# Loads and merges moved across the joint between the scatter of expert deltas and the fold of the next layer's weights

## What was changed

It makes these changes of order. Blocks 14 to 17 are loaded ahead of SyncE's wait for the last scatters, and later blocks one turn later. Five merges instead of three stand in front of the tiles, so one of the turns that had two now has one and the last of the middle turns has none. Delta buffers go from six to eight. In a batch VectorE evacuates the first delta ahead of the merged low part, and all four ahead of the centroids'. TensorE reads the expert numbers of a batch into registers a batch ahead. The twelve merges and the three remaining centroid products are placed in other batches, adapters 5 to 7 load between pages of records, and the first pages are shared evenly by two queues. Some semaphores are shared to make room.

```diff
--- before.py
+++ after.py
@@ -59,17 +59,18 @@
 SB = 4
 SLOTS = 80
 NBATCH = SLOTS // SB
-DL = 6
+DL = 8
 PTS = 6
 NMERGE = LB * IDS
 ORDER = (4, 5, 6, 7, 0, 1, 2, 3)
-MERGE_BATCH = [2, 3, 5, 6] + list(range(8, 16))
+MERGE_BATCH = [1, 2, 4, 5, 7, 8] + list(range(10, 16))
 NM2 = len(MERGE_BATCH)
 MC_FIRST = 5
-MC_BATCH = {1: 5, 4: 6, 7: 7}
-RAW_SEM = (0, 1, 2, 3, 0, 2, 3, 2)
+MC_BATCH = {3: 5, 6: 6, 9: 7}
+RAW_AFTER = {1: 5, 3: 6, 5: 7}
 LATE = 3 * PAIRS - 3
-MERGE_TILE = [-1] * 3 + [3 * p for p in range(PAIRS - 1) for _ in range(1 + (p == 5))] + [LATE] * 2 + [NT] * 2
+FRONT = 5
+MERGE_TILE = [-1] * FRONT + [3 * p for p in range(NMERGE - NM2 - FRONT - 4)] + [LATE] * 2 + [NT] * 2
 MERGE_TURN = [None] * NM2 + MERGE_TILE
 assert len(MERGE_TURN) == NMERGE
 IDLE = 8
@@ -283,7 +284,7 @@
         alloc(raws, "two_rows_here", [P, 2 * L])
         cent_raw = wide[0:C, :]
         raws.close()
-        raw = [w_id[:, :, :], raw_a[:, :, :], raw_b[:, :, :], raw_late[:, :, :], w_id[:, :, :], raw_a[:, :, :]]
+        raw = [w_id[:, :, :], raw_a[:, :, :], raw_b[:, :, :], raw_late[:, :, :], mw_f32[0][:, 6, :, :], raw_a[:, :, :]]
         raw += [mw_f32[1][:, e, :, :] for e in (6, 7)]
 
         fold = ExitStack()
@@ -399,14 +400,13 @@
         pr_lo = sem("prepared_lo")
         tb_ev = sem("slot_table_ready")
         tb_ps = sem("slot_rows_in_psum")
-        tb_rdy = sem("slot_rows_ready")
+        tb_rdy = sem("slot_rows_and_zero_rows_ready")
         s_pt = [sem(f"records_loaded_{n}") for n in range(PTS)]
         f_rdy = sem("fill_rows_ready")
         s_fill = sem("records_filled")
         tp_ps = sem("gatedT_in_psum")
         gh_rdy = sem("gatedT_hi")
         gl_rdy = sem("gatedT_lo")
-        gl_zero = sem("gatedT_lo_lower_rows_zero")
         e_ps = sem("expert_in_psum")
         d_ev = sem("delta_ready")
         s_add = [sem(f"delta_added_{n}") for n in range(DL)]
@@ -426,7 +426,6 @@
         mc_ps = sem("merged_c_in_psum")
         mc_hi = sem("merged_c_hi")
         mc_ev = sem("merged_c_ready")
-        s_l1l = sem("ffn_bias_loaded")
         s_l1c = sem("layer1_consts")
         s_xr = [sem(f"base_rows_loaded_{n}") for n in range(XR)]
         s_dr = [sem(f"deltas_loaded_{n}") for n in range(DR)]
@@ -485,8 +484,7 @@
             return wb[0][0:C, :] if e == 0 else bb[0][0:C, :]
 
         def block_turn(m):
-            turn = MERGE_TURN[m - 4]
-            return 0 if turn in (None, -1) else min(turn + 3, NT - 1)
+            return m - NM2 - 6 if m < NM2 + FRONT + 4 else min(MERGE_TURN[m - 4] + 4, NT - 1)
 
         def block_batch(m):
             return PTS - 1 if m < 4 else MERGE_BATCH[m - 4] + 5
@@ -602,17 +600,11 @@
             sp.dma_start(raw[0], cw[0, :, :, :]).then_inc(s_raw[0], 16)
             def load_raw(e):
 
-                sp.dma_start(raw[e], cw[e, :, :, :]).then_inc(s_raw[RAW_SEM[e]], 16)
-
-            for e in (4, 5):
-                sp.wait_ge(ct_mm, e - 3)
-                load_raw(e)
-            sp.wait_ge(b_done, H)
-            sp.wait_ge(ct_mm, 3)
-            sp.wait_ge(x1_st[2], 16 * len(range(2, NG, XB)))
-            load_raw(6)
-            sp.wait_ge(g_rdy, NG)
-            load_raw(7)
+                sp.dma_start(raw[e], cw[e, :, :, :]).then_inc(s_sk[e - GH], 16)
+
+            sp.wait_ge(ct_mm, 1)
+            load_raw(4)
+            sp.wait_ge(ct_mm, 2)
 
             def load_block(m):
 
@@ -622,6 +614,8 @@
                 sp.dma_start(w_blk[m % 2], cw[e, :, :, P * k:P * k + P]
                              ).then_inc(s_raw[m % 2], 16)
 
+            for m in range(2):
+                load_block(m)
             sp.wait_ge(tb_rdy, 2)
             sp.wait_ge(s_fill, 16 + 16 * len(FILLS))
             for n in range(2):
@@ -630,12 +624,12 @@
                 if b >= PTS:
                     for s in range(SB * (b - PTS), SB * (b - PTS) + SB):
                         sp.wait_ge(s_add[s % DL], 16 * (s // DL + 1))
-                for j in range(SB - 1):
+                for j in range(SB - 1 - (b < 2)):
                     load_page(sp, SB * b + j)
-                if b == 1:
-                    sp.wait_ge(ct_mm, MC_FIRST)
-                    for m in range(2):
-                        load_block(m)
+                if b in RAW_AFTER:
+                    if b == 1:
+                        sp.wait_ge(x1_st[2], 16 * len(range(2, NG, XB)))
+                    load_raw(RAW_AFTER[b])
                 for m in range(2, NM2 + 2):
                     if block_batch(m) == b:
                         load_block(m)
@@ -660,6 +654,8 @@
             for n in range(XB):
                 sp.wait_ge(x1_st[n], 16 * len(range(n, NG, XB)))
             parts = [load_base(t) for t in range(3)]
+            for m in range(NM2 + 2, NM2 + 6):
+                load_block(m)
             for n in range(DL):
                 sp.wait_ge(s_add[n], 16 * len(range(n, SLOTS, DL)))
             for t in range(DR):
@@ -678,7 +674,7 @@
                         sp.wait_ge(s_xst[(t - 1) % XR], 16 * ((t - 1) // XR + 1))
                         sp.wait_ge(xd_ps, t)
                     parts.append(load_base(t + XR - 1))
-                for m in range(NM2 + 2, NMERGE):
+                for m in range(NM2 + 6, NMERGE):
                     if block_turn(m) == t:
                         load_block(m)
 
@@ -691,7 +687,7 @@
             for n in range(RB):
                 load_rows(n, n)
             sp.wait_ge(m_ps, LB * IDS)
-            sp.dma_start(b1_bc[:, :], bass.AP(ffn_bias.tensor, 0, [[0, P], [1, L]])).then_inc(s_l1l, 16)
+            sp.dma_start(b1_bc[:, :], bass.AP(ffn_bias.tensor, 0, [[0, P], [1, L]])).then_inc(s_db, 16)
             with sp.Fori(1, NT // RB) as c:
                 for n in range(RB):
                     sp.wait_ge(o_rdy, RB * c + n + 1)
@@ -1018,7 +1014,7 @@
 
             def split_high(m):
 
-                act.wait_ge(s_raw[m % 2], 16 * (m // 2 + 1 + RAW_SEM.count(m % 2)))
+                act.wait_ge(s_raw[m % 2], 16 * (m // 2 + 2))
                 if m >= 2:
                     act.wait_ge(m_ps, m - 1)
                 a.activation(w_sp[m % 2][0][:, :, :], w_blk[m % 2], ACT.Copy).then_inc(cw_hi, 1)
@@ -1052,7 +1048,8 @@
             for n in range(2):
                 act.wait_ge(s_rec[n], 16 * GH * NQ * NG // 2)
             for b in range(4):
-                load_page(act, SB * b + SB - 1)
+                for j in range(SB - 1 - (b < 2), SB):
+                    load_page(act, SB * b + j)
             centroids_high(MC_FIRST - 1)
             gated_high(0)
             for b in range(NBATCH):
@@ -1533,7 +1530,7 @@
                                 ).then_inc(m_lo, 1)
 
             for n in range(2):
-                v.memset(gl[n][R:P, :].bitcast(F32), 0.0).then_inc(gl_zero, 1)
+                v.memset(gl[n][R:P, :].bitcast(F32), 0.0).then_inc(tb_rdy, 1)
             gated_low(0)
             for n in range(XB):
                 dve.wait_ge(x1_st[n], 16 * len(range(n, NG, XB)))
@@ -1543,14 +1540,14 @@
                 if b == 0:
                     for m in range(2):
                         split_low(m)
-                if b in MERGE_BATCH:
-                    merged_low(MERGE_BATCH.index(b))
+                for j in range(SB):
+                    delta_out(SB * b + j)
+                    if b in MERGE_BATCH and j == 0:
+                        merged_low(MERGE_BATCH.index(b))
+                    if b in MERGE_BATCH and j == 1:
+                        split_low(MERGE_BATCH.index(b) + 2)
                 if b in MC_BATCH:
                     centroids_low(MC_BATCH[b])
-                for j in range(SB):
-                    delta_out(SB * b + j)
-                    if b in MERGE_BATCH and j == 1:
-                        split_low(MERGE_BATCH.index(b) + 2)
 
             def x_low(t, n, hi, lo):
 
@@ -1600,10 +1597,10 @@
                 if m + 2 < NMERGE:
                     split_low(m + 2)
 
+            for m in merges_at(-1):
+                merge_out(m)
             dve.wait_ge(s_db, 80)
             v.tensor_copy(onehot, onehot.bitcast(I32)).then_inc(cs_rdy, 1)
-            for m in merges_at(-1):
-                merge_out(m)
             dve.wait_ge(s_l1c, 3)
             dve.wait_ge(cs_rdy, 1)
             v.tensor_scalar(onehot, onehot, cidx[:, 0:1], None, ALU.is_equal).then_inc(cs_rdy, 1)
@@ -1643,7 +1640,7 @@
             dve.wait_ge(rs_ps, 1)
             v.tensor_copy(rowsel[:, :], bb[1][:, :]).then_inc(cs_rdy, 1)
             dve.wait_ge(cs_rdy, 4)
-            dve.wait_ge(s_l1l, 16)
+            dve.wait_ge(s_db, 96)
 
             def select(t, n):
 
@@ -1813,7 +1810,10 @@
 
             def centroids(e, waits=0):
 
-                pe.wait_ge(s_raw[RAW_SEM[e]], 16 * (1 + RAW_SEM[:e].count(RAW_SEM[e])))
+                if e < GH:
+                    pe.wait_ge(s_raw[e], 16)
+                else:
+                    pe.wait_ge(s_sk[e - GH], 16 * NG + 16)
                 if e:
                     pe.wait_ge(ct_ev, e)
```

(21 more changed lines are left out.)

## What the kernel has to compute

```python
def layer0(x):                                   # x: (128, 32, 512)
    y = masked_long_convolution(x)               # by FFT in the reference; Hankel matmuls in the kernel
    base = y @ base_w.T + base_b
    r = y @ A.T                                  # 64 columns
    w, top = top2(softmax(y @ router_w.T))       # of 16 experts
    delta = sum over the 2 chosen e of w_e * (r @ B[e].T)
    return base + 0.5 * delta
x = x + layer0(x)

def layer1(x):
    c = einsum('bsi,boi->bso', x, weight[adapter_ids])      # 8 adapters of 512x512
    dots = softmax(c @ centroids.T / 0.1)                   # 64 clusters
    hits = dots > 0.01
    query_sel, cluster_sel = any(hits, 1), any(hits, 0)
    dense = c @ ffn_weight.T + bias
    return where(query_sel & cluster_sel[assignments], dense, 0)
x = x + layer1(x)
```

## Baseline

| what | value |
|---|---|
| median of three runs | 717.79 us |
| the profiled execution, and its span | 718.96 us, 717.2 us |
| TensorE matmuls busy | 599.7 us (84%) |
| VectorE, GpSimd, ScalarE busy | 443.9, 424.8, 187.0 us |
| chain that ended last, by engine | PE 57%, DVE 13%, POOL 11%, issue 8%, DMA 7% |
| first and last of the 80 scatters issued | 287.0 and 399.7 us |
| first expert matmul | 283.1 us |
| transposition of tile 0 of the next stage | 423.6 us |
| first dense product of the last loop | 577.5 us |

### Its profile

One profiled execution on the slowest core, in us unless ns is written; L12 is line 12 of the kernel. 1 busy time (PEld: TensorE's weight loads), 2 busy tenths in 40 slices (PEclk: granted clock), 3 DMA queues, 4 the chain that ended last, 5 costly groups with the idle time before them and its releaser, 6 DMA issues.

```text
span 717.2 us, 11881 instructions
## 1 busy us (share of the span) xinstructions
PE 599.7 (84%) x3368; PEld 500.5 (70%) x3369; DVE 443.9 (62%) x908; ACT 187.0 (26%) x348; POOL 424.8 (59%) x454
## 2 busy tenths in 40 slices
PE   0349999999999886999986468689787989999993
PEld 0239999999999633666763357678676868888882
DVE  6975577666876743666776053647645646666663
ACT  3102333333222113333341032324313311212110
POOL 5602235655666760666777637784885027777876
PEclk9969999999999997999999768869878989999997
DMA  6756557659885165676786749996996214444431
GB/s 183 159 115 227 146 152 217 180 132 274 260 239 157 35 200 188 201 229 228 259 270 243 261 152 355 369 320 204 362 358 208 88 59 151 159 151 141 157 127 38
DMA packets 93270, 142.61 MB, mean 199 GB/s; under 512 B 29224, under 2 KB 45966, under 8 KB 92194
## 3 DMA queue, kind: packets, MB, share of 16 engines
q1 hardware_dynamic: 77346, 100.59, 47.0%
q0 software_dynamic: 12992, 40.71, 14.7%
q10 hardware_dynamic: 2880, 0.67, 0.5%
HBM read 90.84 MB, written 52.93 MB: 200 GB/s over the span
## 4 chain that ended last, share of the span: by engine, by line
PE 57%; DVE 13%; POOL 11%; issue 8%; DMA 7%; SPq 2%; ACT 1%; POOLq 0%; DVEq 0%
PE acc L1778 15%; PE work L1732 9%; PE acc L1865 8%; PE acc L1980 5%; POOL out_tile L903 4%; POOL expert_deltas_sorted L874 3%; PE bcast L1936 3%; PE bcast L1865 3%; PE work L1911 3%; PE bcast L1980 2%; PE work L1718 2%; DVE x1T_lo L1558 2%; DMA expert_deltas_sorted<-x_group,records_of_slots 2%; PE acc L1889 2%; PE bcast L1824 1%
## 5 line engine op out<-in xcount | busy, mean ns | idle before, releaser
L806 POOL TENSOR_TENSOR yT_lo<-y_masked,yT_hi 128x512 fp32r<-128x512 f32 x32 | 41.7, 1302 | 88.8 <-ACT yT_hi L961 88.8
L1080 ACT ACTIVATE x1T_hi<-work 128x512 fp32r<-128x512 f32 x78 | 46.5, 598 | 157.0 <-PE work L1911 157.0
L841 POOL DMA_INDIRECT gated_by_expert<-records,record_places x64 | 64.5, 1007 | 19.7 <-issue 16.2
L1732 PE MATMUL work<-uT_hi,hankel 128*128 128x512 f32 (+3 forms) x256 | 66.1, 331 | 2.3 <-DMA hankel<-k_rev 2.2
L1558 DVE TENSOR_TENSOR x1T_lo<-work,x1T_hi 128x512 fp32r<-128x512 f32 x78 | 52.5, 683 | 16.5 <-ACT x1T_hi L1080 16.3
L1516 DVE TENSOR_TENSOR x_group<-acc,base_b_bc 128x512 f32<-128x512 f32 x80 | 51.1, 680 | 4.3 <-DMA expert_deltas_sorted<-x_group,ntroids_then_assignments 1.8
L874 POOL DMA_INDIRECT expert_deltas_sorted<-x_group,records_of_slots x32 | 31.9, 995 | 34.2 <-DVE x_group L1516 27.2
L1732 PEld LDWEIGHTS work<-uT_hi,hankel 128*128 128x128 f32 x256 | 46.8, 193 | 5.8 <-DVE uT_lo L1330 2.5
L906 POOL DMA_INDIRECT out_dram<-out_tile,out_row_of_tile x39 | 39.5, 1014 | 15.8 <-POOL out_row_of_tile L895 10.7
L1936 PE MATMUL bcast<-merged_c,x1T_hi 128*128 x156 | 26.7, 297 | 25.7 <-DVE x1T_lo L1558 23.8
L1865 PE MATMUL acc<-ffn_wT_hi,cond_w_hi 128*128 128x512 f32 x80 | 32.8, 548 | 18.4 <-DVE cond_w_lo L1521 15.4
(11 more groups left out here) (338 smaller groups left out, 1510.0 us busy)
## 6 DMA issues: line engine op xcount, KB each, us to landing
hankel<-k_rev SPq DMA_DIRECT2D x32, 512.0 KB, 6.5
merged_w_lo_place<-expert_deltas_sorted SPq DMA_DIRECT2D x19, 512.0 KB, 5.5
x_group<-in_x_dram SPq DMA_DIRECT2D x32, 256.0 KB, 4.3
cond_w<-in_L_cond_weight_dram SPq DMA_DIRECT2D x32, 256.0 KB, 3.7
x_rows<-x_base_sorted SPq DMA_DIRECT2D x27, 256.0 KB, 4.4
x_by_tile<-x_rows SPq DMA_DIRECT2D x27, 256.0 KB, 4.3
cond_w<-x_by_tile SPq DMA_DIRECT2D x27, 256.0 KB, 2.6
two_rows<-expert_deltas_sorted SPq DMA_DIRECT2D x10, 512.0 KB, 5.5
```

The lines of the kernel that those rows point to most:

```text
L841: g.indirect_dma_start(rec_dram, bass.IndirectOffsetOnAxis(ap=place_u[gr % 2][:, m:m + 1], axis=0), both[:, m, :], None, bounds_check=last ...
L1080: a.activation(xts[n][0][:, :, :], wb[n][:, :], ACT.Copy).then_inc(hi, 1)
L1732: last = mm(wb[1][:, P * d:L], sk[i][:, a, cols], uT[h % 2][b][:, 0:LB - d, :].rearrange("p k b -> p (k b)"), start=(d == 0 and a == 0 and ...
```

## On the chip

Run time went up by 0.58%.

The kernel after takes 722.88 us, the median of 33 runs; the kernel before took 718.92 us, the median of 33 runs beside them. The ratio is 1.0058, with a 95% interval of 1.0040 to 1.0076: slower by about 4 us, where 17 us less were forecast. The profiled execution of the kernel after was a slow one, 729.66 us (span 727.9 us) and 6.8 us above its median, so the length of its last stages is also read from the kernels of the experiments, which lie nearer to their medians.

A forecast was written before the change was run, and what follows sets the result against it. Two stages were taken to bound the kernel: the scatters' issue, waiting for deltas, and the joint, where tile 0 waits for block 14. Sum: 717.8 - 6 - 11 = 701 us, between 693 and 710.

The forecast's parts named there:

- the stage of the slots: From 287 to 400 us, GpSimd's 80 scatters waiting for deltas: holes of about 10 to 15 us, 6 us gained together.
- the joint: Last scatter to tile 0: blocks 14 to 17 load while scatters drain, tile 0 starts some 13 us sooner; 11 kept.
- Register reads: TensorE feeding the scatters: weight loads stood 19.4 us behind register reads; early reads share in the 6 us.
- Buffers and order of evacuation: Scatter stage: eight buffers instead of six and evacuation ahead of the merges attack the holes, sharing in the 6 us.
- An earlier start: Before the first batch: fewer pages in SyncE's queue should start the scatter stage 1 to 2 us sooner.
- What an earlier tile 0 is worth: Joint: some 13 us plus two merges leaving the loop, part given back to busy DMA engines and GpSimd; 11 us kept.
- Two merges fewer in the tile stage: Loop's front: two merges of about 3 to 5 us each leave it, counted within the 11 us kept.
- The way to slower: Deltas' 512 KB loads queue behind blocks', loop loses more than joint saves: about 722 us; slower by over 1%, 0.04.

The follow-up runs named there:

- the joint alone: Kernel before with five front merges, blocks 14 to 17 ahead of the last scatters' wait, later blocks a turn later, assignments converted behind front merges: 721.7 us, ratio 1.0025.
- Batches alone: Kernel after with its joint put back as before: three merges in front, no block ahead of the last scatters' wait; 726.0 us, ratio 1.0083.

## Afterwards

### Why the prediction was wrong

The prediction was 701 us, from 6 us gained in the stage of the slots (the expert products and their 80 scatters) and 11 us gained at the joint to the tile stage behind it, and the kernel went from 718.9 to 722.9 us. Both terms failed, the first in sign: the last scatter was issued 5.9 us later instead of 6 us earlier, and the first dot products of tile 0 came 25.9 us behind it instead of 27.8 us, where some 13 us less were expected. The main cause of the slowdown is the stage of the slots: with the changes to the batches alone and the joint left as it was, the kernel took 726.0 us, 0.83% more than before (interval 0.54 to 1.11%), and its last scatter was issued at 407.2 us instead of 399.7 us.

**Register reads.** The prediction counted 19.4 us, during which weight loads stood behind register reads, among the waits that reading a batch ahead would shorten. A weight load that waits is not yet a matmul that waits. The matmuls themselves stood idle for only 4.2 us of it (kernel before, 283 to 395 us):

```profile
PE acc L1889 <- issue: 4.2, 12, 0.8
```

Of that, only 0.2 us lay ahead of 350 us. The rest came later, where GpSimd's row of scatters has a single hole, of 1.1 us, at 377.8 us. Moved into groups of four, the reads, which then start 0.64 us apart at the soonest, left holes of 0.56, 0.79 and 0.82 us in TensorE's work, one just behind the merge that follows each of the three centroid products (the first is put down to a low part of VectorE that came last). There TensorE is the engine that holds up the scatters. With the reads alone put back between the slots, the last scatter came 3.1 us earlier and the kernel took 720.3 us, a ratio to before of 1.0003 against 1.0058. So this one edit carries about half of the stage's 5.9 us. The Trainium skill, "DMA: Bandwidth & Descriptors", section "Latency and other measured facts", lists a floor of about 600 ns for a `tensor_load`. The trace agrees, with 0.64 us from one read to the next in a row, of which the load instruction itself takes 0.30 us.

**Buffers and order of evacuation.** The prediction expected holes in the row of scatters to close with eight buffers and with evacuation ahead of the merges. Twelve slots with a centroid product and two merges among them took 17.9 us before, of which TensorE was busy 17.5 us, at a granted clock of 1.00; GpSimd needs 12 x 1.29 = 15.5 us for them. There TensorE is the limit, and neither buffers nor VectorE's order can close a hole; the order only moved it. Before, the hole stood in front of the first slot of the product's batch (2.36 us beyond the spacing); after, 0.6 to 0.7 us stand there and 2.5 to 2.8 us one batch later. The cycle became 1.1 us longer, from 17.9 to 19.0 us (two successive such holes lie at 313.8 and 331.7 us before, at 315.8 and 334.8 us after), and with the reads put back it was 18.3 and 17.9 us again, so that the reads were what lengthened it. The buffers did what they were meant to do: from 283 to 411 us VectorE's waits for a free one fell from 4.1 to 0.9 us. They were not the limit: with six buffers, the old batches and only the joint changed, these waits were 5.2 us and the last scatter came at 399.9 us. No run changed the buffers or the order of evacuation alone.

**Merges in other batches.** The prediction put nothing down for this. A merge now stands in batch 1. VectorE then has the split of block 2 between the second and the third delta of that batch. Block 2, asked for at 289.0 us behind the pages of six batches and another adapter, took 8.6 us to land, where the kernel before had it 3.5 us after asking, and ScalarE, which splits first, waited for it:

```profile
297.59 0.63 ACT L1020 ACTIVATE cond_w_hi<-cond_w 128x512 fp32r<-128x512 f32 x1 [5.11 <-DMA cond_w<-in_L_cond_weight_dram]
```

The result is a hole of 3.9 to 5.1 us in front of the seventh scatter, in all six kernels with this order, five of which have another of 1.1 to 1.4 us in front of the fifth. In the kernel before and with the joint alone the only hole there was one of 3.7 to 4.3 us in front of the fifth. And the three centroid products, now in batches 3, 6 and 9, all have two merges in front of them, so the third one costs another hole at 353.7 us (2.8 us, and 1.7 us with the reads put back), where the kernel before had its products in batches 1, 4 and 7 and no hole between 331.7 and 377.8 us. That these make up the other half of the loss is read from the traces; no run took them apart.

**An earlier start.** The prediction let the first scatter come 1 to 2 us sooner, with fewer pages in SyncE's queue. It was issued at 287.0 us in both kernels: the first expert matmul came at 284.0 us instead of 283.1 us, and VectorE splits the first two blocks, until 286.0 us in both, ahead of the first delta.

**The joint.** The prediction saw that tile 0 waited for a block load standing behind the first sum and that four blocks were now loaded earlier, and concluded that tile 0 would start 13 us earlier. It counted the blocks that the front merges multiply, 12 to 16, and not those they split: each merge is followed, on ScalarE and VectorE, by the split of the block two further on. Five front merges therefore need blocks up to 18, and block 18 stands behind the first sum, as block 14 did. The wait went from TensorE (15.4 us) to ScalarE (8.2 us), which has tile 0 behind it in its order. With the joint alone, the first dots came 28.0 us behind the last scatter, against 27.8 us before, and the kernel took 721.7 us (ratio 0.9996 to 1.0053). With the split of block 18 moved behind tiles 0 and 1 the same distance fell to 17.7 us, which shows that this wait is what held tile 0. A second cost was new: SyncE's order has the loads of blocks 16 and 17 ahead of the deltas', and block 17 is released by front merge work, so the deltas were asked for 5.5 us behind the last scatter's issue instead of 2.9 us.

**What an earlier tile 0 is worth.** The prediction kept 11 us out of the 13 us and of the two merges that leave the loop. With the split of block 18 moved, tile 0 came 8.2 us nearer to the last scatter and the kernel was 2.3 us faster. The first turn of three tiles grew from 12.2 to 14.1 us, since its third tile then stood 4.0 us behind the split of block 19, whose load landed at 428.1 us. The rest of what was absorbed is not traced.

**Two merges fewer in the tile stage.** The prediction counted 3 to 5 us for each of them against what the loop would take back, and placed them in the loop's front; they left its turns 5 and 11, counted from 0. From first dots to first dense product the two kernels with all merges in place took 150.0 and 152.8 us, four kernels with two fewer 151.5 to 157.2 us, and the kernel after 157.8 us. Less work, no less time, though each of these is a single execution. In the tile stage TensorE had a granted clock of 0.84 and was busy 121.1 us before; with the joint alone it was 0.77 and 125.0 us, for 24 matmuls fewer:

```profile
427.50:577.50 150.00, 121.07 (x662) 105.92 (x663) 87.23 (x148) 44.29 (x78) 89.89 (x69) 0.84 0.80 280
```

```profile
428.00:581.00 153.00, 124.95 (x638) 110.12 (x638) 84.14 (x143) 40.73 (x72) 88.18 (x67) 0.77 0.76 254
```

(Busy time of each engine over the tile stage, then granted clock, DMA share and GB/s; first the kernel before, then the joint alone.) The clock moves between its two levels, 2.4 and 1.2 GHz, as a merge of 12 matmuls shows in the kernel before: 2.9 us directly behind another merge (from 400.3 us), and 5.2 us behind an idle time of 15.4 us (from 418.5 us). The Trainium skill, "TensorE: Matmul & The Clock Gate", section "HAM oscillation", says that idle gaps between bursts bring the clock down for the work that follows; the trace agrees. But the clock is not the whole account. With 24 matmuls added back at the places of the two merges, turn 5 fell from 13.3 to 10.0 us and the clock rose from 0.77 to 0.80, and yet the kernel took 726.5 us. So such work does not pay for itself by the clock that it keeps up. What took back the time of the two merges in the tile stage stays open.

**The sum.** Batches alone cost 0.83% and the joint alone 0.25% (not clear of zero), together 1.1%, and the whole change costs 0.58%. Part of the difference lies at the joint, where the kernel after needs 25.9 us from last scatter to first dots and either half alone 28.0 us. The rest lies within the intervals.

**The way to slower.** The prediction gave 722 us for the case that the deltas' loads queue behind the blocks' and the loop, tied to the DMA engines at 97% use, loses more than the joint saves. The number is nearly the measured one, by luck. The deltas were asked for 2.6 us later, but the joint alone cost nothing clear of zero, and from 443 to 480 us the DMA engines were 92% busy, less than before; the loss came from the stage of the slots, which that case doesn't touch.

### What to carry to other kernels

Before you call a load early enough, list for every engine all that its program order has in front of the step to be freed: here the splits two blocks ahead of the merges, not the merges, set which load had to be early. Idle time behind register reads is worth something only where that engine is the limit; there, reads spread between queued matmuls left no hole, and four in a row left one of up to 0.8 us behind the busiest batch. More buffers or another order of evacuation close no hole in a stretch where the producer has more work than the consumer, 17.5 against 15.5 us here.

### What the runs showed of the hardware that was not expected

The sixth turn of three tiles (turn 5, counted from 0), with two merges (24 matmuls) in it, took 10.1 and 11.1 us in the two kernels that have it so, and 10.0 us with one merge and 12 matmuls added, while with one merge alone it took 10.8 to 13.7 us in five others. In the kernel before the granted clock was 1.00 over that turn and the next, which took 8.1 us; with the joint alone it was 0.75 and 0.85, and the turns took 13.7 and 11.0 us. So a turn with more work can be the shorter one, though it did not make this kernel faster. Each of these is one execution, and the ranges overlap (10.8 us with one merge, 11.1 us with two). The DMA share of the turn differed too (0.41 and 0.73 below), so the clock is not shown to be the only cause.

Busy time of each engine over turns 5 and 6 of the kernel before, then granted clock, DMA share and GB/s:

```profile
484.97:495.06 10.09, 9.56 (x62) 8.25 (x60) 7.76 (x14) 4.53 (x9) 3.85 (x3) 1.00 0.41 126
495.06:503.11 8.05, 7.11 (x49) 6.39 (x49) 5.46 (x9) 2.82 (x6) 3.78 (x3) 1.00 0.97 334
```

And of turns 5 and 6 with the joint alone:

```profile
483.95:497.64 13.69, 9.92 (x50) 8.71 (x48) 7.85 (x12) 2.91 (x5) 9.08 (x8) 0.75 0.73 252
497.64:508.66 11.02, 8.56 (x49) 7.54 (x48) 5.49 (x9) 3.43 (x6) 6.56 (x5) 0.85 0.79 267
```
